# The first two steps of a pipelined transformer kernel listed by hand: first loads, first projections, and the place of the weight products

## The edit

The matrix loads are cut into four groups, with `wv`, `wk` and `wq` at the head, each group with a semaphore of its own. The key bias `bk` gets its own row, split and load. The first two steps of TensorE and ScalarE are written as lists: v, k and q of chunk 0, then the products that make weights (`later_weights`), then v of chunk 1, the sums of chunk 0, and k of chunk 1. VectorE centres the weights after its step 1 and splits the later biases and makes its tables after its step 2. Waits for loads and made weights move to where these are first read. One product of one row goes to another PSUM bank (4 instead of 6). Cut to its core:

```diff
-        matrix_loads = [
-            (wt[0], t["L0_ffn_weight"]), (wt[1], t["L0_ffn_aux_weight1"]), (wt[2], t["L0_ffn_aux_weight2"]),
-            (wq, t["L0_attn_Wq"]), (wk, t["L0_attn_Wk"]), (wv, t["L0_attn_Wv"]), (wo, t["L0_attn_Wo"]),
-            (w1, t["L0_attn_W1"]), (w2, t["L0_attn_W2"].rearrange("(f p) n -> p f n", p=P)),
+        first_matrices = [(wv, t["L0_attn_Wv"]), (wk, t["L0_attn_Wk"]), (wq, t["L0_attn_Wq"])]
+        tanh_matrices = [(wt[0], t["L0_ffn_weight"]), (wt[1], t["L0_ffn_aux_weight1"]), (wt[2], t["L0_ffn_aux_weight2"])]
+        late_matrices = [
+            (wo, t["L0_attn_Wo"]), (w1, t["L0_attn_W1"]), (w2, t["L0_attn_W2"].rearrange("(f p) n -> p f n", p=P)),
             (w_qkv[:, 0:P], t["L1_attn_Wq"]), (wout, t["L1_attn_Wout"]), (wg, t["L1_ffn_Wg"]),
+        ]
+        expert_matrices = [
             (ew_by[:, :, 0, :], t["L1_ffn_W1"].rearrange("e p i -> p e i")),
             (ew_by[:, :, 1, :], t["L1_ffn_W2"].rearrange("e p i -> p e i")),
         ]
-        EARLY = 6
...
             sp.dma_start(xT[0][:], x_d[0]).then_inc(x_in[0], 16)
+            sp.dma_start(bk_row[:], t["L0_attn_bk"].rearrange("(a n) -> a n", a=1)).then_inc(bk_row_in, 16)
+            for dst, src in col_loads:
+                sp.dma_start(dst[:], src).then_inc(cols_in, 16)
+            sp.dma_start(xT[1][:], x_d[1]).then_inc(x_in[1], 16)
             for dst, src in bias_loads:
                 sp.dma_start(dst[:], src).then_inc(biases_in, 16)
+            sp.wait_ge(bk_split, 5)
+            sp.dma_start(bias3[0:3, 0:P], bk_parts[0:1, :, :]).then_inc(bk_in, 16)
             for dst, src in small_loads:
                 sp.dma_start(dst[:], src).then_inc(small_in, 16)
             sp.wait_ge(rows_split, 5)
             for r in range(3):
-                sp.dma_start(bias3[r:r + 1, 0:KV_ROW * P], parts[:, r, :]).then_inc(bias3_in, 16)
+                sp.dma_start(bias3[r:r + 1, P:KV_ROW * P], parts[:, r, :]).then_inc(bias3_in, 16)
             for dst, src in expert_bias_loads:
                 sp.dma_start(dst[:], src).then_inc(eb_in, 16)
-            sp.dma_start(xT[1][:], x_d[1]).then_inc(x_in[1], 16)
             for dst, src in row_loads:
                 sp.dma_start(dst[:], src.rearrange("(a n) -> a n", a=1).broadcast_to([P, P])).then_inc(bc_in, 16)
+
+            load_x(2)
+            load_x_rows(0)
             sp.wait_ge(kv_row_split, 5)
...
-            for c in range(2, chunks + 2):
+            for c in range(3, chunks + 2):
                 if c < chunks:
                     load_x(c)
                 load_x_rows(c - 2)
...
-            pe.wait_ge(consts, 1)
-            pe.wait_ge(small_in, 16 * len(small_loads))
-            pe.wait_ge(matrices_in, 16 * EARLY)
-            turn(bank[0][:, 0:P], wt[0][:]).then_inc(prep_mm, 1)
-            pe.matmul(bank[1][0:LATENT, 0:P], wdown[:], ident[:], is_transpose=True,
-                      start=True, stop=True).then_inc(prep_mm, 1)
-            pe.matmul(bank[3][:, 0:FF + 3], col_rows[:], ident[0:FF + 3, 0:FF + 3], is_transpose=True,
-                      start=True, stop=True).then_inc(prep_mm, 1)
...
+            def later_weights():
+                pe.wait_ge(small_in, 16 * len(small_loads))
+                pe.wait_ge(tanh_matrices_in, 16 * len(tanh_matrices))
+                turn(bank[0][:, 0:P], wt[0][:]).then_inc(prep_mm, 1)
+                pe.matmul(bank[1][0:LATENT, 0:P], wdown[:], ident[:], is_transpose=True,
+                          start=True, stop=True).then_inc(prep_mm, 1)
+                pe.wait_ge(prep_out, 1)
+                mm(bank[0][:, 0:P], wt[1][:], wtT[:], True, True).then_inc(prep_mm, 1)
+                pe.wait_ge(prep_out, 2)
+                mm(bank[1][:, 0:2 * P], wdownT[:], wup[:], True, True).then_inc(prep_mm, 1)
+                mm(bank[4][0:1, 0:2 * P], bdown[:], wup[:], True, True).then_inc(prep_mm, 1)
+                pe.wait_ge(prep_out, 3)
+                mm(bank[0][:, 0:P], wt01T[:], wt[2][:], True, True).then_inc(prep_mm, 1)
...
                 if not st.runs(LAG_MLP):
                     return
                 if st.s == LAG_MLP:
-                    pe.wait_ge(late_matrices_in, 16 * (len(matrix_loads) - EARLY))
-                    pe.wait_ge(late_bias_in, 64)
-                    pe.wait_ge(centred, 3)
+                    pe.wait_ge(cols_ready, 1)
...
+                if st.s == LAG_MLP:
+                    pe.wait_ge(prep_out, 5)
...
+                if st.s == LAG_MLP:
+                    pe.wait_ge(bias3_in, 48)
+                    pe.wait_ge(dve_prep, PREPARED)
+                    pe.wait_ge(late_matrices_in, 16 * len(late_matrices))
+                    pe.wait_ge(centred, 3)
...
+                if st.s == LAG_TANH:
+                    pe.wait_ge(kv_bias_ready, 1)
...
+                if j == 0 and st.s == LAG_HEADS:
+                    pe.wait_ge(late_bias_in, 64)
...
-            for st in steps(chunks):
+
+            first, second = Step(0, chunks), Step(1, chunks)
+            pe.wait_ge(consts, 1)
+            pe.wait_ge(dve_prep, 4)
+            pe.wait_ge(matrices_in, 16 * len(first_matrices))
+            v_in(first)
+            pe.wait_ge(bk_in, 16)
+            k_in(first)
+            pe.wait_ge(cols_in, 16 * len(col_loads))
+            pe.matmul(bank[3][:, 0:FF + 3], col_rows[:], ident[0:FF + 3, 0:FF + 3], is_transpose=True,
+                      start=True, stop=True).then_inc(cols_mm, 1)
+            q_in(first)
+            later_weights()
+            v_in(second)
+            kv_sums(first)
+            k_in(second)
+            for st in steps(chunks)[2:]:
                 body(st)
...
+            pe.wait_ge(expert_matrices_in, 16 * len(expert_matrices))
             pe.wait_ge(skips_ready, 1)
...
-            for st in steps(chunks):
+            first, second = Step(0, chunks), Step(1, chunks)
+            v_act(first)
+            k_neg(first)
+            k_exp_act(first)
+            act.wait_ge(cols_mm, 1)
+            act.activation(cols[:], bank[3][:, 0:FF + 3], ACT.Copy).then_inc(cols_ready, 1)
+            q_neg_act(first)
+            q_exp_act(first)
+            later_weights()
+            k_neg(second)
+            k_exp_act(second)
+            v_act(second)
+            for st in steps(chunks)[2:]:
                 body(st)
...
             dve.memset(bias3[:], 0.0).then_inc(dve_prep, 1)
+            dve.wait_ge(bk_row_in, 16)
+            split(bk_row, bk_left, bk_parts, bk_split)
             dve.memset(eb_rows[:], 0.0).then_inc(dve_prep, 1)
             dve.memset(zero_rows[:], 0.0).then_inc(zeros_set, 1)
...
-            dve.wait_ge(prep_out, 3)
+            dve.wait_ge(cols_ready, 1)
             dve.tensor_scalar(neg_bq[:], col(bq_col), -1.0, None, ALU.mult).then_inc(q_cols_ready, 1)
             dve.tensor_scalar(one_bq[:], col(bq_col), 1.0, None, ALU.add).then_inc(q_cols_ready, 1)
-            dve.wait_ge(prep_mm, 6)
-            dve.tensor_tensor(kv_row[:, 0:2 * P], bank[6][0:1, 0:2 * P], kv_row[:, 0:2 * P], ALU.add
...
+            def centre_weights():
+                dve.wait_ge(late_matrices_in, 16 * len(late_matrices))
+                by_ff = w2[:]
...
+            def later_biases():
+                dve.wait_ge(prep_mm, 5)
+                dve.tensor_tensor(kv_row[:, 0:2 * P], bank[4][0:1, 0:2 * P], kv_row[:, 0:2 * P], ALU.add
+                                  ).then_inc(kv_bias_ready, 1)
+                dve.wait_ge(kv_bias_ready, 1)
...
             for st in steps(chunks):
                 body(st)
+                if st.s == 1:
+                    centre_weights()
+                elif st.s == 2:
+                    later_biases()
+                    numbers()
...
-            for i, (dst, src) in enumerate(matrix_loads):
-                pool.dma_start(dst[:], src).then_inc(matrices_in if i < EARLY else late_matrices_in, 16)
+            for dst, src in first_matrices:
+                pool.dma_start(dst[:], src).then_inc(matrices_in, 16)
+            for dst, src in tanh_matrices:
+                pool.dma_start(dst[:], src).then_inc(tanh_matrices_in, 16)
+            for dst, src in late_matrices:
+                pool.dma_start(dst[:], src).then_inc(late_matrices_in, 16)
+            for dst, src in expert_matrices:
+                pool.dma_start(dst[:], src).then_inc(expert_matrices_in, 16)
```

More of the change, by code:

```diff
@@ L22 @@
 LATENT = 32
-ROW = {"bo": 0, "b2": 1, "bout": 2, "bk": 3, "btanh": 4, "bqkv": 5}
+ROW = {"bk": 0, "bo": 1, "b2": 2, "bout": 3, "btanh": 4, "bqkv": 5}
+MADE_ROWS = 5
 CENTRED_ROWS = 3
@@ L145, in build @@
         g2_rows, beta2_rows, bv_rows = (sb(n, [P, P]) for n in ("g2_rows", "beta2_rows", "bv_rows"))
-        rows = sb("rows", [KV_ROW, P])
-        rows_left = sb("rows_left", [KV_ROW, P])
-        parts = sb("parts", [KV_ROW, 3, P], BF16)
+        rows = sb("rows", [MADE_ROWS, P])
+        rows_left = sb("rows_left", [MADE_ROWS, P])
+        parts = sb("parts", [MADE_ROWS, 3, P], BF16)
```

(90 more changed lines are left out.)

## The program it belongs to

```python
# 1: linear attention (16 heads of 8; sequences here are batches of 1024 tokens), then an MLP 128-512-128
Q, K, V = elu(x@Wq + bq) + 1, elu(x@Wk + bk) + 1, x@Wv + bv
KV, Ksum = einsum('nshd,nshm->nhmd', K, V), K.sum(axis=1)
x = ln(x + (Q·KV / (Q·Ksum + 1e-6)) @ Wo + bo);  x = ln(x + relu(x@W1 + b1)@W2 + b2)
# 2: three square matrices in a row, then tanh
x = tanh(x @ weight @ aux_weight1 @ aux_weight2 + bias)
# 3: attention among the 16 heads of one token; k and v come from a latent of 32
kv = (x@Wdown + bdown) @ Wup + bup
# 4: a gate (argmax of x@Wg + bg) sends each token to one of 8 experts, 128-128-128 with gelu
```

## Baseline

| what | value |
|---|---|
| time, median of 3 runs | 733.01 us (732.5 to 733.84) |
| the profiled execution's own time | 731.54 us |
| its span in the trace | 729.8 us |
| TensorE (PE) busy over the span | 610.2 us (84%) |
| VectorE (DVE) busy | 587.8 us (81%) |
| ScalarE (ACT) busy | 463.1 us (63%) |
| GpSimd (POOL) busy | 540.4 us (74%) |
| TensorE busy from 0 to 20 us of the span | 8.69 of 20 us |
| TensorE busy from 20 to 30 us | 6.40 of 10 us |
| TensorE busy from 30 to 45 us | 10.39 of 15 us |
| TensorE busy from 140 to 180 us | 40.00 of 40 us |

### Its profile

How to read it: one execution, slowest core, us unless ns; L and a number is a source line. 1 busy time by engine, 2 the same in 40 slices (tenths; PEclk the granted TensorE clock), 3 DMA queues, 4 the chain that set the end, 5 groups by cost and what they waited for, 6 DMA issues and landing times.

```text
span 729.8 us, 14487 instructions
## 1 busy us (share of the span) xinstructions
PE 610.2 (84%) x4443; PEld 519.8 (71%) x4443; DVE 587.8 (81%) x1298; ACT 463.1 (63%) x1598; POOL 540.4 (74%) x553
## 2 busy tenths in 40 slices
PE   4686899999999999999999999999855714987850
PEld 2554668889888898989889888877744613876740
DVE  5303599999999999999999999999989351799990
ACT  3247777887878888887887878778653120344330
POOL 5002267969789899998989999899998861377774
PEclk9889999999999999999999999999988865999995
DMA  5100000000010101001010100000000012233310
GB/s 163 60 29 30 2 29 31 1 30 1 30 34 12 46 1 45 30 16 41 5 46 1 45 20 13 30 1 17 5 11 16 12 38 63 74 109 96 103 53 22
DMA packets 22035, 25.71 MB, mean 35 GB/s; under 512 B 4560, under 2 KB 15275, under 8 KB 21960
## 3 DMA queue, kind: packets, MB, share of 16 engines
q1 hardware_dynamic: 16840, 14.08, 6.5%
q0 software_dynamic: 5120, 10.70, 4.5%
HBM read 15.68 MB, written 9.58 MB: 35 GB/s over the span
## 4 chain that ended last, share of the span: by engine, by line
PE 56%; POOL 17%; DVE 13%; issue 7%; ACT 4%; DMA 1%; SPq 0%; POOLq 0%; DVEq 0%; ACTq 0%
PE bank L448 38%; PE bank L452 18%; POOL pv L1599 9%; POOL routed L1635 3%; POOL rstd L1569 2%; DVE stats L1483 2%; DVE pv L1463 1%; DVE qk L1477 1%; DVE root_sq L1509 1%; DVE root_fix L1511 1%; POOL out L1648 1%; DMA ew<-in_L_ffn_W 1%; DVE root L1513 1%; DVE mean_var L1487 1%; ACT x L851 1%
## 5 line engine op out<-in xcount | busy, mean ns | idle before, releaser
L1599 POOL TENSOR_TENSOR pv<-prob_e,v_tok 128x512 f32<-128x512 f32 x256 | 290.3, 1168 | 21.8 <-ACT prob_e L981 21.5
L1569 POOL TENSOR_TENSOR rstd<-var_eps,minus_half 128x4 f32<-128x4 f32 x80 | 82.0, 1026 | 89.3 <-ACT var_eps L819 89.3
L1270 DVE TENSOR_TENSOR qk<-bank,q_tok 128x2048 f32<-128x2048 f32 x64 | 143.4, 2280 | 2.8 <-ACT v_tok L971 2.8
L1282 DVE TENSOR_REDUCE score<-qk 128x256 f32<-128x2048 f32 x64 | 143.0, 2276 | 0.0
L452 PE MATMUL bank<-ident,pv 128*128 128x128 f32 x1096 | 136.7, 277 | 5.1 <-POOL pv L1599 4.3
L452 PEld LDWEIGHTS bank<-ident,pv 128*128 128x128 f32 x1096 | 124.4, 144 | 12.5 <-POOL pv L1599 6.3
L1648 POOL DMA_INDIRECT out<-pv,out_row x72 | 70.5, 979 | 47.9 <-ACT pv L1086 30.3
L1635 POOL DMA_INDIRECT routed<-x,dest x64 | 63.7, 995 | 20.0 <-issue 17.2
L448 PE MATMUL bank<-bias,ones_bf 128*128 128x512 bf16 (+2 forms) x160 | 55.2, 345 | 13.3 <-DVE oT L1329 4.6
L448 PE MATMUL bank<-x1T,w 128*128 128x512 f32 x128 | 62.5, 614 | 2.7 <-ACT x1T L935 2.7
L448 PE MATMUL bank<-w,hT 128*128 128x128 f32 x512 | 63.0, 276 | 1.1 <-ACT hT L942 1.1
(11 more groups left out here) (239 smaller groups left out, 1430.1 us busy)
## 6 DMA issues: line engine op xcount, KB each, us to landing
y<-routed SPq DMA_DIRECT2D x72, 66.0 KB
xT<-in_L_attn_x SPq DMA_DIRECT2D x16, 256.0 KB, 2.6
x_tok<-in_x_rows SPq DMA_DIRECT2D x16, 256.0 KB, 2.9
out<-pv,out_row POOLq DMA_INDIRECT x72
ew<-in_L_ffn_W POOLq DMA_DIRECT2D x2, 512.0 KB, 5.7
routed<-x,dest POOLq DMA_INDIRECT x64, 2.3
routed<-zero_rows SPq DMA_DIRECT2D x1, 528.0 KB, 4.0
w<-in_L_attn_W POOLq DMA_DIRECT2D x2, 256.0 KB, 3.1
```

Of the source, the lines that this page charges most:

```text
L1270: dve.tensor_tensor(qk[j % 2][:].rearrange("p (h g d) -> p h g d", h=HEADS, g=HEADS), k_view.unsqueeze(1).broadcast_to([P, HEADS, HEADS, HD]),
L1282: dve.tensor_reduce(score[:, j, :], qk[j % 2][:].rearrange("p (a d) -> p a d", d=HD), AX.X, ALU.add).then_inc(score_ready, 1)
L1569: pool.tensor_tensor(rstd[k][:], var_eps[k][:], minus_half[:], ALU.pow).then_inc(rstd_ready[k], 1)
L1599: last = pool.tensor_tensor(pv[j][:, part * quarter * P:(part + 1) * quarter * P] .rearrange("p (g h d) -> p g h d", g=quarter, h=HEADS), ...
```

## Expected

TensorE is busy nearly without a gap from about 100 us, so only an earlier start counts: 1.5 + 3.4 = 4.9 us gained, less about 2.5 of new waiting, leaves about 2.4; 730.6 us, 8 in 10 between 728.5 and 733.0.

## Measured

The kernel needs nearly the same time, 0.44% less.

The kernel after takes 729.9 us (median of 7, 728.87 to 731.36), the kernel before beside it 733.85 us: a ratio of 0.9956 (95% interval 0.9939 to 0.9974), some 3 us faster. The profiled executions have spans of 727.1 us after and 729.8 us before.

The account below looks back on a forecast made before the run.

Parts of the forecast that it names:

- The idling for k_tok: TensorE's wait before chunk 0's sums, with VectorE behind the centring of weights to 16.55 us: all 3.39 us would go.
- The earlier start: TensorE's first product, with the third matrix issued by 3.95 us: start at 6.3 us or less instead of 7.85, gaining 1.5.
- The new waiting around the weight products: Between the chunks, weight products in series with ScalarE, first weight copy behind q's exponential: about 2.5 us of gain lost.
- behind them the chain is unchanged: After the start of the second K and V sums: everything follows as before, keeping the about 2.4 us left.
- The stated danger, a lower clock in chunk 1: Gaps around weight products keep TensorE's clock low through chunk 1 or lengthen the slow stretch: some 4 us lost, 734.7 us.

## Afterwards

### Why the prediction was right

The prediction of 730.6 us met a measured 729.9 us. Its sum was 1.5 us for an earlier start and 3.4 us for an idling of TensorE that goes, less 2.5 us of new waiting, with nothing changed behind.

**The cause.** The change is faster because VectorE no longer does its set-up (splitting later biases, centring weights, making tables) ahead of its first piece of work for chunk 0. With VectorE's order alone changed the kernel took 730.4 us, a ratio of 0.9954 to the kernel before (0.9936 to 0.9972); the whole change has 0.9956. With that order alone put back the change took 738.65 us in its one execution, slower than any of the kernel before.

Before, the centring waited for a semaphore which the experts' matrices also had to reach. Behind it stood k_tok of chunk 0 (the chunk's keys, one row per token), and behind that TensorE's sums of K and V over chunk 0, which the linear attention needs. The chain of waits of the kernel before, from 9 to 21 us, shows it (start us, us, what):

```profile
8.93 0.84 POOL ew L1552
9.77 6.68 DMA ew<-in_L_ffn_W
...
16.55 0.29 DVE row_sums L1156
16.84 0.59 DVE row_sums L1157
...
19.64 0.61 DVE k_tok L1191
...
20.30 2.28 PE bank L448 x17
```

The landing of the experts' matrices (6.68 us), the centring and the tables follow one another on the path, and the sums of chunk 0 wait for the end of them. Most of that landing passed while VectorE waited for a weight product and split biases: it idled for the matrices only 0.96 us, and the centring and tables then took the 3.0 us to 19.56 us, where k_tok starts. So the set-up work weighs more here than the wait inside it; no run separates the two. After, the chain runs from the first loads over TensorE's own products:

```profile
6.43 4.18 PE bank L466 x17
...
12.82 0.70 ACT neg_q L929
13.54 0.63 ACT exp_q L920
14.17 0.17 ACT wtT L905
...
14.39 6.55 PE bank L466 x33
```

**The idling for k_tok, predicted as 3.39 us of gain.** Right in kind. With only VectorE's order changed, the sums of chunk 0 went from 20.30 to 17.77 us and those of chunk 1 from 24.64 to 23.12 us; the centring moved ahead of chunk 1's k_tok and took part of the gain back there.

**The earlier start, predicted as 1.5 us.** It was 1.42 us (first product at 6.43 instead of 7.85 us), and it came as the prediction said, by earlier loads: the last of the three matrices landed at about 6.2 us. It is on the path: with the loads' order alone put back the first product started 0.88 us later, chunk 1's v 0.78 us and the sums of chunk 1 1.95 us, 0.8 us by the loads and the rest with a longer slow stretch of the clock. That kernel took 732.1 us instead of 729.9, by the ratios to the kernel before some 1.8 us, with intervals that overlap.

**The new waiting around the weight products, predicted as 2.5 us.** This term was set too small at the point where it was meant, the sums of chunk 1. Of 4.8 us (1.42 and 3.39) only 1.64 were left there, so it took 3.2 us. The trace shows where: TensorE idles 1.45 us for the first weight copy, which stands behind q's exponential on ScalarE (chain above), and a slow stretch from 15.9 to 19.3 us falls on chunk 1: its v took 1.91 us and the sums of chunk 0 1.57 us. With TensorE's gaps filled by products that nobody reads both took 1.06 us, and the sums of chunk 1 started at 20.68 instead of 23.00 us. Not all of these 2.3 us are the slow stretch's own: in that run chunk 0's q took 1.12 us instead of 1.98, ahead of the first fill and so not by its doing, and the first product that needs a weight copy started 0.7 us sooner. About 1.6 us are left for the slow stretch.

**So the early loads and the lists show no net gain.** The lists are the written-out first two steps of TensorE and ScalarE, with the weight products between the chunks. Early loads, lists and VectorE's order together measured no more than VectorE's order alone (0.9956 and 0.9954), whose sums of chunk 1 start at 23.12 against 23.00 us. Lists and VectorE's order without the early loads measured 0.9981, so the lists seem to cost about what the early loads win; the intervals overlap, and the lists were not run by themselves. With TensorE's gaps filled in both kernels the lists and loads moved those sums from 22.76 to 20.68 us; the times (725.85 and 723.38 us) agree with it, but the intervals of their ratios overlap.

**The step "behind them the chain is unchanged".** The order of the work is, its speed is not. Before and after, at the first transpose and at GpSimd's second rsqrt (`rstd`):

```profile
30.29 1.11 PE L452 MATMUL bank<-ident,attn_tok 128*128 128x128 f32 x4 [1.93 <-DVE attn_tok L1225]
...
54.73 1.01 POOL L1569 TENSOR_TENSOR rstd<-var_eps,minus_half 128x4 f32<-128x4 f32 x1 [16.10 <-ACT var_eps L819]
```

```profile
28.66 0.66 PE L470 MATMUL bank<-ident,attn_tok 128*128 128x128 f32 x4 [1.93 <-DVE attn_tok L1281]
...
51.53 1.01 POOL L1636 TENSOR_TENSOR rstd<-var_eps,minus_half 128x4 f32<-128x4 f32 x1 [15.31 <-ACT var_eps L857]
```

The lead of 1.63 us at the linear attention's first product (25.51 against 27.14 us) grew to 3.2 us at the second rsqrt (51.53 against 54.73 us), because TensorE's granted clock was at 0.50 for 6.8 us of that stretch instead of 13.7: each of the two groups of transposes there took 0.66 instead of 1.11 us, and the products with `wo` and the MLP's first ones 0.3 us less each. That the total came out near the 2.4 us predicted owes something to two misses that cancel: less of the gain was left at the sums, and some was added behind them. The second may be luck of the traced execution: with VectorE's order alone the same transposes took 1.12 us, and the mean granted clocks of whole executions reach from 0.931 to 0.943 after and from 0.934 to 0.941 before.

**The stated danger, a lower clock in chunk 1.** It came, and took about 1.6 us there by the kernel with filled gaps; in the traced execution the later slow stretches became shorter and not longer, and the time did not end on that side.

**What stays open.** In the traced pair the lead at the end of the span is 2.7 us, while the medians differ by 3.95 us; the interval of the ratio leaves room for 1.9 to 4.5 us. Only one execution of each kernel has a trace, so where a lead beyond 2.7 us would lie was not seen. The same holds more strongly for VectorE's order alone: its trace is 1.5 us ahead at the sums of chunk 1, 0.7 us from 65 us on and 1.0 us at the end (728.8 against 729.8 us), while the medians differ by 3.4 us. The traced execution of the kernel before, 731.54 us, is one of its fastest, which accounts for some 2.2 us of that. So that VectorE's order brings the gain is shown by the times; the path by which all of it reaches the end is not.

### What to carry to other kernels

Look first at what stands ahead of an engine's first useful instruction in its own stream: here a block of set-up work, with a wait in it on a semaphore that counts more loads than its reader needs (the experts' matrices, first used at 613.8 us), held VectorE, and through it TensorE. Moving that block behind the first steps gave as much as the whole change. Work that several engines pass back and forth does not vanish when it is moved between two chunks; ask which engine's queue it then waits in. In a start full of gaps, TensorE's clock is one of the costs, so a shift must be priced at the clock that each stretch is granted.

### What the runs showed of the hardware

Filling TensorE's gaps with products that nobody reads gave more than the change itself: the kernel before with 40 fills has a ratio of 0.9903 to the same kernel without them, and the kernel after took 723.38 instead of 729.9 us with 37. I had expected 3 to 4.5 us of the first and it gave about 7: in its trace the granted clock stayed at 1.00 up to 53 us, the first chunk's transposes and first MLP products ran at their fast durations (0.66 us for four transposes, where 1.11 stood; 3.70 us for the products, where 5.73 stood), and chunk 2's v came at 44.59 instead of 49.41 us. At the end of the traced spans 2.8 us of that lead are left (727.0 against 729.8 us); the rest of the 7 us was not seen in a trace.

The slow stretches do not simply follow the longest gap. In the kernel after the clock fell at 15.9 us in the middle of continuous work, after a gap of 1.45 us; in the kernel before it stayed up through a gap of 3.39 us and fell at 28.9 us, inside a later gap of 1.93 us. The granted clock in the records begins at 1.00, yet the first products of every run are slow: k of chunk 0 took 1.91 or 1.92 us, as long as chunk 1's v in the kernel after at a granted 0.50 (1.91 us), where k later takes 1.05. At the start of the span, then, that column does not tell how fast the products run; their durations do.

The Trainium skill, "TensorE: Matmul & The Clock Gate", section "What's actually happening", says that low clock is the default state, that activity releases it, and that the number of slow products of one kernel differs from run to run. The runs here agree: fills kept the clock at 1.00, and chunk 0's q, ahead of which TensorE does the same work in four of the kernels, took 1.12, 1.44, 1.65 and 1.98 us there. Executions of the unchanged kernel before had mean granted clocks from 0.934 to 0.941 and times from 731.44 to 735.67 us.
